# Rewriting the token stage of an eight-stage transformer kernel: three samples in flight, loads on SyncE

## The chip, the cores and the metric

The kernel runs on one core of a Trainium2 chip. It is one program, launched once. The metric is the device time of one execution in microseconds (us), and the profile is one execution of the same program recorded by the hardware profiler. Engines are named as in the profile: PE is TensorE (PEld its weight loads), DVE is VectorE, ACT is ScalarE, POOL is GpSimd, SP is SyncE. SPq and ACTq are DMA issues by SP and ACT.

## What is computed

The reference is a chain of four layers, each with attention and a feed-forward part, on 8 samples of 333 rows (256 image rows and 77 text rows) by 256 columns in float32. The change touches the first stage only, the token stage, which makes the 256 image rows of each sample:

```python
# x is (8, 64, 256, 4): sample, channel, position, head. Wq, Wk, Wv are (64, 64)
q, k, v = proj(Wq), proj(Wk), proj(Wv)      # each flattened to (8, 256, 4*64)
ew = exp(w_bias * local_mask)               # (256, 256), the same for all samples
ek = exp(k)
num = einsum('ts,nsd->ntd', ew, ek * v)
den = einsum('ts,nsd->ntd', ew, ek)
y = sigmoid(q) * num / den
h = y @ out_w + out_b + flatten(x)
h = (h - mean(h)) * rsqrt(var(h) + 1e-5) * ln_g + ln_b
```

The text rows are copied in as they are. The next stage is an attention with a relative position bias. It needs four weight matrices, and a bias table that the token stage computes by a small matmul, stores to DRAM (`skew_dram`), and loads again, skewed, into `a_bias`.

## The kernel before

All stages keep the samples in `core.h` (`h_stream` in the profile) in SBUF. PSUM has 8 banks of 128 x 512 float32. Between stages all engines meet at a barrier. `stage_tok` is the first stage. It loads constants, transposes the masked weights `ew_t` on PE, and projects sample 0. Then one body per engine runs once for each sample in a hardware loop (`Fori`, 7 passes) and a last time behind it. For each sample n, in PE's order, a body does this:

- the mix (L316): 4 matmuls of 512 columns with `ew_t`, of `ekv` of sample n (exp(k)*v beside exp(k));
- the projections (L306) of sample n+1: 8 matmuls of 256 columns with `tok_w_in`, contraction over 65 rows (64 channels and a row of ones for the bias), two to a bank;
- the transposes of y (L329): 4 of 128x128;
- the output projection (L337): 4 matmuls of 256 columns, and two more (L339) that add the bias `b_out` from one row.

ACT takes exp(k) (L361) and exp(-q) (L363) from PSUM, and copies the transposed y (L375). DVE copies x out of PSUM into `h_stream` (L407), multiplies exp(k) and v (L410), divides (L422, L426, L429), adds the input (L439), makes the statistics (L444, L449, L452), and normalises with gamma and beta (L455, L460, L465). GpSimd makes one power, 1/sqrt(var + eps) (L278). A matmul in float32 is two records in the trace: "x8" at L316 is four matmuls.

The order is fixed by the code. `Ring` hands the eight banks out in turn, and `claim` makes PE wait until the engine that used a bank before has drained it. `eq`, `ekv`, `y` and `hid` have one buffer each. In the loop PE starts the transposes of sample n only when DVE has finished y of sample n, and DVE and ACT drain the projections of sample n+1 only after that (`act.wait_ge(dve_drained, ...)`).

`RelativeWeights.load` issues the loads for the next stage: four weight matrices of 1 MB, `b_o`, and eight parts of `a_bias`. ACT calls it once, before its first exponential, and waits inside it for `table_stored`.

## Time and profile before

| what | us |
|---|---|
| median of 3 runs (3369.03 to 3383.21) | 3375.49 |
| the profiled execution, its own time | 3371.02 |
| its span, first to last instruction | 3369.2 |
| PE busy, share of the span | 2888.2 (86%) |
| DVE busy | 1677.3 (50%) |
| ACT busy | 1335.5 (40%) |
| POOL busy | 355.2 (11%) |
| mean granted TensorE clock, of full speed | 0.932 |

Times of an instruction are starts from the start of the span. The next stage's first DVE instruction starts at 205.68 us, so the token stage has 6% of the span. What comes behind it stands in the same order in both kernels, and a stage begins at a barrier.

### The profile page before, as it was taken

Reading aid. Unit: us, or ns where it says so; the run is one execution under the profiler, and the core shown is the slowest. Engines: PE = TensorE matmul, PEld = TensorE weight load, DVE = VectorE, ACT = ScalarE, POOL = GpSimd, SP = SyncE. Lnnn points to the kernel's source line nnn. Section 1 sums busy time; section 2 is a strip of 40 time slices with the busy share of each in tenths; the row PEclk is TensorE's granted clock in tenths of the full one; section 3 lists DMA queues with packets and bytes.
Section 4 is the critical chain, followed back from the end, with each engine's and each line's share of the span. In section 5 each row is a group of like instructions: output and inputs, shape, how many; then the busy total and the mean of one; then the engine's idle time right before and its main releaser. Section 6 shows DMA issues by size and latency. Waiting matters only on the chain. (4 is left out here: it accounts for less than half of the span.)

```text
span 3369.2 us, 48214 instructions
## 1 busy us (share of the span) xinstructions
PE 2888.2 (86%) x15152; PEld 1786.2 (53%) x15153; DVE 1677.3 (50%) x5173; ACT 1335.5 (40%) x3503; POOL 355.2 (11%) x381
## 2 busy tenths in 40 slices
PE   4879988898998699995888836799899996999978
PEld 2535555455554467673655614466577773444434
DVE  2545666665665222224777775444211113767663
ACT  1024444444443233333776702322222223656654
POOL 0000011100100000003120001032000003212102
PEclk9679999999999799997999968999899997989999
DMA  8059000000000611101000000330111111000001
GB/s 150 12 177 348 2 9 9 8 2 9 9 9 9 239 32 33 33 31 58 18 17 1 1 3 15 112 128 26 54 33 33 31 31 50 16 10 17 1 12 33
DMA packets 117598, 153.70 MB, mean 46 GB/s; under 512 B 12615, under 2 KB 102300, under 8 KB 116924
## 3 DMA queue, kind: packets, MB, share of 16 engines
q1 hardware_dynamic: 77099, 94.91, 8.6%
q10 hardware_dynamic: 31120, 34.85, 4.1%
q0 software_dynamic: 9216, 21.84, 2.1%
q8 instruction: 93, 1.52, 0.2%
q14 instruction: 70, 0.57, 0.1%
HBM read 80.30 MB, written 71.26 MB: 45 GB/s over the span
## 5 line engine op out<-in xcount | busy, mean ns | idle before, releaser
L838 ACT ACTIVATE a_s<-a_s,a_neg_max 128x333 f32<-128x333 f32 x384 | 216.7, 565 | 376.1 <-DVE a_neg_max L878 376.1
L2864 ACT ACTIVATE a_e<-psum_banks 128x999 f32<-128x999 f32 x256 | 252.4, 1003 | 125.5 <-PE psum_banks L2794 122.9
L2029 PE MATMUL psum_banks<-f_w_up,f2b_x_t 128*128 x784 | 243.1, 464 | 0.9 <-ACT f2b_x_t L2049 0.6
L878 DVE CUSTOM_DVE_ANT_0 a_s<-psum_banks,a_bias 128x333 f32<-128x333 f32 x384 | 178.3, 501 | 77.9 <-PE psum_banks L751 70.0
L1284 ACT ACTIVATE a_s<-a_s,a_neg_max 128x205 f32<-128x205 f32 (+2 forms) x384 | 192.9, 507 | 23.7 <-DVE a_neg_max L1323 23.7
L2908 DVE TENSOR_REDUCE a_den<-a_e 128x4 f32<-128x1332 f32 x96 | 147.0, 1537 | 93.5 <-ACT a_e L2864 93.3
L2073 ACT ACTIVATE f0b_hid_t<-psum_banks,f0b_b_up 128x128 f32<-128x128 f32 x392 | 106.7, 383 | 208.0 <-PE psum_banks L2017 208.0
L2029 PEld LDWEIGHTS psum_banks<-f_w_up,f2b_x_t 128*128 128x128 f32 x784 | 146.7, 192 | 75.4 <-issue 3.8
L2042 PE MATMUL psum_banks<-f_w_down,f0b_hid_t 128*128 x784 | 179.2, 382 | 3.1 <-ACT f0b_hid_t L2073 2.7
L2029 PE MATMUL psum_banks<-f_w_up,f0b_x_t 128*128 x392 | 178.2, 597 | 0.6 <-ACT f0b_x_t L2049 0.6
L762 PE MATMUL psum_banks<-ident,a_s 128*128 128x128 f32 (+1 forms) x1152 | 161.2, 276 | 15.9 <-ACT a_p_t L830 14.5
L1323 DVE CUSTOM_DVE_ANT_0 a_s<-psum_banks,a_band 128x205 f32<-128x205 f32 (+2 forms) x384 | 145.2, 428 | 55.6 <-PE psum_banks L1176 55.6
L762 PEld LDWEIGHTS psum_banks<-ident,a_s 128*128 128x128 f32 (+1 forms) x1152 | 137.3, 145 | 66.8 <-ACT a_p_t L830 24.0
L2794 PE MATMUL psum_banks<-a_k_t,a_q_plain_masked 32*128 32x333 f32 x768 | 164.6, 507 | 1.2 <-ACT a_e L2864 1.1
L2794 PE MATMUL psum_banks<-a_q_rot_masked,a_k_rot 32*128 32x333 f32 x768 | 162.7, 512 | 3.3 <-DVE a_q_rot_masked L2902 1.7
L751 PE MATMUL psum_banks<-a_k_t,a_q_t 64*128 64x333 f32 x768 | 163.3, 502 | 1.0 <-DVE a_k_t L899 1.0
L2095 DVE TENSOR_TENSOR f2b_hid<-psum_banks,f2b_silu 128x352 f32<-128x352 f32 x98 | 51.4, 525 | 225.6 <-PE psum_banks L2029 225.6
L2042 PEld LDWEIGHTS psum_banks<-f_w_down,f0b_hid_t 128*128 128x128 f32 x784 | 146.3, 192 | 22.3 <-issue 4.0
L1196 PE MATMUL psum_banks<-ident,a_s 128*128 128x128 f32 (+1 forms) x896 | 131.3, 282 | 30.7 <-DVE a_p_t L1340 16.8
L1196 PEld LDWEIGHTS psum_banks<-ident,a_s 128*128 128x128 f32 (+1 forms) x896 | 99.3, 144 | 72.7 <-DVE a_p_t L1340 24.0
L869 DVE TENSOR_SCALAR a_s<-a_s,a_inv_sum 128x333 f32<-128x333 f32 x384 | 133.9, 391 | 6.8
L2042 PE MATMUL psum_banks<-f_w_down,f2b_hid_t 128*128 x588 | 135.1, 379 | 1.0 <-ACT f2b_hid_t L2067 1.0
(394 smaller groups left out, 5231.9 us busy)
## 6 DMA issues: line engine op xcount, KB each, us to landing
x_rows_dram<-h_stream SPq DMA_DIRECT2D x1, 21504.0 KB, 65.1
y_rows_dram<-h_stream SPq DMA_DIRECT2D x1, 21504.0 KB, 128.0
f_w_up<-f_wgu_dram SPq DMA_DIRECT2D x8, 1408.0 KB, 12.3
f_w_up<-f_w_dram SPq DMA_DIRECT2D x8, 1024.0 KB, 9.6
f_w_down<-f_w_dram SPq DMA_DIRECT2D x8, 1024.0 KB, 11.0
f0b_x<-x_rows_dram ACTq DMA_DIRECT2D x49, 128.0 KB, 2.0
y_rows_dram<-f0b_y ACTq DMA_DIRECT2D x49, 128.0 KB, 1.7
f2b_x<-x_rows_dram ACTq DMA_DIRECT2D x49, 128.0 KB, 2.1
```

The costliest lines, as they stand in the source:

```text
L751: last = nc.tensor.matmul(psum[:, S_BANK + 2 * (f % 2) + x, 0:SEQ], q_t[rows, c, t * P:(t + 1) * P], k_t[rows, c, :], start=True, stop=True)
L762: last = nc.tensor.transpose(psum[0:ROWS[kt], T_BANK + t_bank.slot((g, x, kt)), t * P:(t + 1) * P], s[:, g % 2, x, t, kt * P:kt * P + ROWS ...
L838: last = nc.scalar.activation(part, part, ACT.Exp, bias=neg_max[:, g % 2, t, x:x + 1], scale=-1.0, accum_out=row_sum[:, g % 2, t, x:x + 1])
L878: last = nc.vector.tensor_tensor_reduce(out=s[:, g % 2, x, t, :], in0=psum[:, S_BANK + 2 * (f % 2) + x, 0:SEQ], in1=w.bias[:, 2 * c + x, o ...
L1196: last = nc.tensor.transpose(psum[0:ROWS[kt], b, at * P:(at + 1) * P], s[:, g % 3, strip, t, kt * P:kt * P + ROWS[kt]], ident[:, :])
L1284: nc.scalar.activation(part, part, ACT.Exp, bias=neg_max[:, g % 3, t, strip:strip + 1], scale=-1.0, accum_out=row_sum[:, t, at:at + 1]).th ...
L1323: nc.vector.tensor_tensor_reduce(out=s[:, g % 3, strip, t, lo:hi], in0=psum[:, S_BANK + strip, COLUMN[t]:COLUMN[t] + hi - lo], in1=band[:, ...
L2029: last = nc.tensor.matmul(psum[:, u, 0:HALF], x_t[:, k, :], plan.w_up[:, bass.ds(e, 1), k, u * HALF:(u + 1) * HALF].rearrange("p a f -> p ...
L2042: last = nc.tensor.matmul(psum[:, Y_BANK, 0:D], hid_t[:, c, :], plan.w_down[:, bass.ds(e, 1), c, :].rearrange("p a d -> p (a d)"), start=( ...
L2794: last = nc.tensor.matmul(psum[:, BANKS * (f % 2) + x - first, 0:SEQ], own, other, start=True, stop=True)
L2864: nc.scalar.activation(e[:, g % 2, first:first + BANKS, :], psum[:, b:b + BANKS, 0:SEQ], ACT.Exp, scale=SCALE).then_inc(scores_drained, 1)
L2908: nc.vector.tensor_reduce(den[:, t, quad * STRIPS:(quad + 1) * STRIPS], e[:, g % 2, first:first + STRIPS, :], AX.X, ALU.add).then_inc(summ ...
```

## The change

The hardware loops are gone. Each engine has its steps written out. In step g, PE projects sample g, transposes y of sample g-2, mixes sample g-1 and projects out sample g-2; DVE multiplies exp(k) and v of sample g, normalises sample g-3, divides sample g-1 and adds the input of sample g-2. Banks are fixed: 0 and 1 for the mix, 2 to 5 for the projections, 6 for the transposes, 7 for the output. `x`, `ekv`, `eq` and `hid` have two buffers. ACT's and DVE's operations are as wide as two banks (256 columns instead of 128). The copy of x to `h_stream` moves from DVE to ACT. The two bias matmuls L339 become an addition on GpSimd (L260), and GpSimd multiplies by gamma (L267) and adds beta (L270). The matrices `w_bias` and `mask` come transposed from the host, so that PE does not transpose them. `load_x(0)` is SP's second load. SP, not ACT, calls `load`, in fourteen parts, two behind each sample's projections; the last part is empty. In the diff, "..." inside a line stands for a long argument.

```diff
+    MIX_BANK, IN_BANK, T_BANK, OUT_BANK = 0, 2, 6, 7
+    STEPS = NS + 2
 SP
-                filled(sp, ins[-1], None)
-                sp.dma_start(xs[0:F, :, :], x[1:2, ...]).then_inc(x_loaded, 16)
-                with sp.Fori(0, NS - 2) as n:
-                    filled(sp, ins[-1], n)
-                    sp.dma_start(xs[0:F, :, :], x[bass.ds(n + 2, 1), ...]).then_inc(x_loaded, 16)
+                for n in range(NS - 1):
+                    sp.wait_ge(in_filled, LT * (n + 1))
+                    if n + 2 < NS:
+                        load_x(n + 2)
+                    for part in range(2 * n, 2 * n + 2):
+                        relative.load(sp, part)
 POOL
+                for g in range(STEPS + 1):
+                    if g < NS:
+                        pool.wait_ge(in_copied, LT * (g + 1))
+                        nc.gpsimd.tensor_tensor(core.h[:, g, 0:LT, :], core.h[:, g, 0:LT, :], b_out..., ALU.add)
+                    if g >= 3:
+                        pool.wait_ge(normed, LT * (n + 1))
+                        nc.gpsimd.tensor_tensor(part, part, gamma..., ALU.mult).then_inc(scaled, 1)
+                        pool.wait_ge(scaled, n + 1)
+                        nc.gpsimd.tensor_tensor(core.h[:, n, 0:LT, :], part, beta..., ALU.add).then_inc(shifted, 1)
+                    if 2 <= g < NS + 2:
+                        pool.wait_ge(var_ready, g - 1)
+                        nc.gpsimd.tensor_tensor(rstd[:, :], var_eps[:, :], core.minus_half[:, 0:LT], ALU.pow)
 PE
-                        nc.tensor.matmul(psum[:, b, 0:D], core.ones[:, :], b_out[:, :],
-                                         start=False, stop=True).then_inc(psum_filled, 1)
+                for g in range(STEPS):
+                    if g < NS:
+                        project(g)
+                    if g == 0:
+                        relative.fill_table(pe, T_BANK)
+                    if g >= 2:
+                        transpose_y(g - 2)
+                    if 1 <= g < NS + 1:
+                        mix(g - 1)
+                    if g >= 2:
+                        project_out(g - 2)
 ACT
-                act.wait_ge(setup_step, 4)
-                nc.scalar.activation(ew_t[:, :, :], psum[:, 0:LT, 0:IMG], ACT.Copy).then_inc(setup_step, 1)
-                relative.load(act)
+                def take_in(n, t):
+                    act.wait_ge(in_filled, LT * n + t + 1)
+                    if n >= 2:
+                        act.wait_ge(y_ready, LT * (n - 2) + t + 1)
+                    nc.scalar.activation(ekv[:, n % 2, t, 1, :, :], heads(t)[:, :, DH:2 * DH], ACT.Exp)
+                    nc.scalar.activation(stream(n, t)..., heads(t)[:, :, 3 * DH:4 * DH], ACT.Copy)
+                    nc.scalar.activation(eq[:, n % 2, t, :, :], heads(t)[:, :, 0:DH], ACT.Exp,
+                                         scale=-1.0).then_inc(in_copied, 1)
 DVE
+                for g in range(STEPS + 1):
+                    if g < NS:
+                        for t in range(LT):
+                            scale_values(g, t)
+                    if g >= 3:
+                        normalise(g - 3)
+                    if 1 <= g < NS + 1:
+                        for t in range(LT):
+                            divide(g - 1, t)
+                    if 2 <= g < NS + 2:
+                        add_input(g - 2)
```

On PE, in the body of one sample before (the mix of sample n is just done; `tok_in_drained` is DVE's count of projections drained, `tok_dve_drained` counts DVE's y among others):

```order
L306 MATMUL psum_banks<-tok_w_in,tok_x 128x256 [waits tok_in_drained]
L306 MATMUL psum_banks<-tok_w_in,tok_x 128x256
L325 REGISTER_ALU
L299 ISA [waits tok_dve_drained]
L329 MATMUL psum_banks<-ident,tok_y 128x128 [waits tok_act_drained]
L329 MATMUL psum_banks<-ident,tok_y 128x128
L333 REGISTER_ALU
L299 REGISTER_ALU [waits tok_act_drained]
L337 MATMUL psum_banks<-tok_w_out,tok_y_t 128x256 [waits tok_dve_drained]
L337 MATMUL psum_banks<-tok_w_out,tok_y_t 128x256
L339 MATMUL psum_banks<-tok_b_out,ones_row 128x256
```

and in one step of the changed kernel:

```order
L287 MATMUL psum_banks<-tok_w_in,tok_x 128x256 [waits tok_ekv_ready,tok_in_copied,tok_x_loaded_odd]
L287 MATMUL psum_banks<-tok_w_in,tok_x 128x256 x3
L309 MATMUL psum_banks<-ident,tok_y 128x128 [waits tok_y_t_ready,tok_y_ready]
L309 MATMUL psum_banks<-ident,tok_y 128x128 x3
L298 MATMUL psum_banks<-tok_ekv,tok_ew_t 128x512 [waits tok_y_ready,tok_ekv_ready]
L298 MATMUL psum_banks<-tok_ekv,tok_ew_t 128x512
L298 MATMUL psum_banks<-tok_ekv,tok_ew_t 128x512 [waits tok_y_ready]
L319 MATMUL psum_banks<-tok_w_out,tok_y_t 128x256 [waits tok_hid_ready,tok_y_t_ready]
L319 MATMUL psum_banks<-tok_w_out,tok_y_t 128x256 x3
```

A mix now stands between the transposes and the output projection, the y that is transposed is that of the sample two behind, and L339 is gone.

On SP, behind the constants, before (one load of x to each pass of the loop; ACT issues the rest):

```order
L260 DMA h_stream<-txt_dram 77x8x256 [waits tok_h_cleared]
L518 DMA skew_dram<-a_table 256x1x716 [waits a0_table_ready]
L264 DMA tok_x<-x_dram 64x1024 [waits tok_psum_filled]
L265 UNCONDITIONAL_BRANCH
L265 ISA
L267 ISA [waits tok_psum_filled]
L267 DMA tok_x<-x_dram 64x1024
```

and in the changed kernel (the first is the load of x of sample 2):

```order
L482 DMA skew_dram<-a_table 256x1x716 [waits a0_table_ready]
L227 DMA tok_x<-x_dram 64x1024 [waits tok_in_filled]
L491 DMA a_w_q<-a_wq_dram 128x2048
L491 DMA a_w_k<-a_wk_dram 128x2048
L227 DMA tok_x<-x_dram 64x1024 [waits tok_in_filled]
L491 DMA a_w_v<-a_wv_dram 128x2048
L491 DMA a_w_o<-a_wo_dram 128x2048
L227 DMA tok_x<-x_dram 64x1024 [waits tok_in_filled]
L493 DMA a_b_o<-a_bo_dram 128x256
L499 DMA a_bias<-skew_dram 16x16x589 [waits a0_table_stored]
```

Each load of x now stands behind the two parts of the next stage's loads that were issued a step earlier, in the same queue.

## Rows read from the trace of the kernel before

**Rows 1.** The page's first line.

```profile
span 3369.2 us, 48214 instructions
```

**Rows 2.** Windows: length, busy us (xcount) of PE, PEld, DVE, ACT, POOL, clock, DMA, GB/s.

```profile
16.00:45.00 29.00, 7.21 (x16) 5.19 (x16) 0.00 (x0) 0.52 (x1) 0.00 (x0) 1.00 1.01 217
45.00:64.00 19.00, 15.69 (x44) 9.65 (x45) 10.17 (x27) 3.48 (x18) 0.00 (x0) 1.00 1.06 118
64.00:205.60 141.60, 112.85 (x261) 66.65 (x259) 77.97 (x190) 13.39 (x62) 5.61 (x8) 0.65 0.13 21
```

**Rows 3.** Timeline of the start: start us, us, engine, line; idle before and its releaser.

```profile
9.35 2.59 PE L537 MATMUL psum_banks<-a_onehot,a_emb 32*32 32x512 f32 x4 [9.35 <-DMA a_emb<-a_rel_emb_dram]
...
16.57 7.21 PE L306 MATMUL psum_banks<-tok_w_in,tok_x 65*128 65x256 f32 x16 [0.69 <-ACT tok_ew_t L354]
...
23.95 21.15 ACTq L531 DMA_DIRECT2D a_bias<-skew_dram  x8
45.15 0.28 ACT L361 ACTIVATE tok_ekv<-psum_banks 128x128 f32<-128x128 f32 x1 [28.63 <-issue]
...
47.50 6.53 PE L316 MATMUL psum_banks<-tok_ekv,tok_ew_t 128*128 128x512 f32 x8 [23.71 <-DVE tok_ekv L410]
```

**Rows 4.** Timeline of one later sample, 167 to 186 us.

```profile
167.80 0.41 DVE L422 SCALAR_TENSOR_TENSOR tok_den<-tok_eq,psum_banks 128x256 f32<-128x256 f32 x1
167.83 3.88 PE L306 MATMUL psum_banks<-tok_w_in,tok_x 65*128 65x256 f32 x16
...
170.38 0.41 DVE L422 SCALAR_TENSOR_TENSOR tok_den<-tok_eq,psum_banks 128x256 f32<-128x256 f32 x1
...
173.15 0.28 ACT L361 ACTIVATE tok_ekv<-psum_banks 128x128 f32<-128x128 f32 x1 [16.81 <-DVE tok_y L429]
173.16 0.72 PEld L329 LDWEIGHTS psum_banks<-ident,tok_y 128*128 128x128 f32 x4 [1.75 <-issue]
173.16 1.11 PE L329 MATMUL psum_banks<-ident,tok_y 128*128 128x128 f32 x4 [1.46 <-DVE tok_y L429]
...
175.29 2.07 PE L337 MATMUL psum_banks<-tok_w_out,tok_y_t 128*128 128x256 f32 x4 [1.02 <-ACT tok_y_t L375]
...
177.29 1.22 PE L339 MATMUL psum_banks<-tok_b_out,ones_row 1*128 1x256 f32 x2
...
182.27 0.75 DVE L444 BATCH_NORM_STATS2 tok_stats<-tok_hid 128x6 f32<-128x256 f32 x2
...
184.40 0.74 DVE L455 TENSOR_SCALAR tok_hid<-tok_hid,tok_moments,tok_rstd 128x256 f32<-128x256 f32 x2 [0.82 <-POOL tok_rstd L278]
...
185.96 0.76 DVE L465 TENSOR_TENSOR h_stream<-tok_hid,tok_beta 128x256 f32 x2
```

**Rows 5.** Timeline of the first pass, PE at full rate.

```profile
53.87 3.88 PE L306 MATMUL psum_banks<-tok_w_in,tok_x 65*128 65x256 f32 x16
...
57.59 0.60 PE L329 MATMUL psum_banks<-ident,tok_y 128*128 128x128 f32 x4
...
59.00 1.13 PE L337 MATMUL psum_banks<-tok_w_out,tok_y_t 128*128 128x256 f32 x4 [0.81 <-ACT tok_y_t L375]
...
62.36 3.70 PE L316 MATMUL psum_banks<-tok_ekv,tok_ew_t 128*128 128x512 f32 x8
```

**Rows 6.** Windows of the second and third sample, columns as in rows 2.

```profile
72.50:87.40 14.90, 14.34 (x32) 9.51 (x32) 2.60 (x10) 2.53 (x10) 0.00 (x0) 0.50 0.35 48
87.40:90.40 3.00, 3.00 (x5) 1.43 (x5) 1.77 (x7) 0.00 (x0) 0.70 (x1) 0.50 0.00 0
90.40:96.40 6.00, 6.00 (x21) 4.54 (x20) 5.83 (x11) 0.00 (x0) 0.00 (x0) 0.97 0.00 0
```

**Rows 7.** Timeline: the issue of a load of x, and PE's wait for it.

```profile
57.94 0.50 SPq L267 DMA_DIRECT2D tok_x<-x_dram  x1
...
72.51 7.21 PE L306 MATMUL psum_banks<-tok_w_in,tok_x 65*128 65x256 f32 x16 [6.45 <-DMA tok_x<-x_dram]
```

**Rows 8.** Lines by form: instruction xcount, busy us, mean ns.

```profile
L439 DVE TENSOR_TENSOR tok_hid<-psum_banks,h_stream 128x256 f32<-128x256 f32 x16 | 6.8, 425 | 46.4 <-PE psum_banks L339 46.4
L375 ACT ACTIVATE tok_y_t<-psum_banks 128x256 f32<-128x256 f32 x16 | 6.0, 450 | 17.6 <-PE psum_banks L329 17.5
L675 POOL TENSOR_TENSOR h_stream<-h_stream,a_b_o 128x512 f32<-128x512 f32 x2 | 2.5, 1266 | 2.4 <-DVE a_xn L169 2.4
```

**Rows 9.** DMA issues: transfer, queue, count, KB each, median us to landing.

```profile
a_bias<-skew_dram ACTq DMA_DIRECT2D x8, 589.0 KB, 36.4
...
skew_dram<-a_table SPq DMA_DIRECT2D x1, 716.0 KB, 9.3
```

**Rows 10.** Timeline: the next stage's first DVE instruction.

```profile
205.68 1.08 DVE L148 BATCH_NORM_STATS2 a_stats<-h_stream 128x6 f32<-128x256 f32 x3 [0.85 <-PEq L118]
```

More of the change, by code:

```diff
@@ L228, in filled @@
-        def filled(engine, name, n, more=True):
-            if n is None:
-                engine.wait_ge(psum_filled, ins.index(name) + 1)
-            else:
-                skipped = IN_N if not more and name[0] in ("yt", "out") else 0
-                engine.wait_ge(psum_filled, n * ring.n + (IN_N + ring.filled(name) - skipped))
-        def passes(engine, body):
-            with engine.Fori(0, NS - 1) as n:
-                body(engine, n, True)
-            body(engine, NS - 1, False)
-        STEP_N = 6 * LT
@@ L302, in project_in @@
-                def project_in(name, n):
-                    t, hp = name[1:]
-                    b = ring.bank(name) if n is None else claim(name, n)
-                    for j in range(2):
-                        last = nc.tensor.matmul(psum[:, b, j * D:(j + 1) * D], xs[:, t * P:(t + 1) * P, 2 * hp + j],
-                                                w_in[:, :], start=True, stop=True)
-                    last.then_inc(psum_filled, 1)
-                def one_pass(pe, n, more):
-                    pe.wait_ge(in_drained, n * IN_N + IN_N)
+                        if n:
+                            pe.wait_ge(in_copied, LT * (n - 1) + t + 1)
+                            pe.wait_ge(ekv_ready, LT * (n - 1) + t + 1)
@@ L313, in one_pass, with mix @@
+                        for hd in range(H):
+                            last = nc.tensor.matmul(
+                                psum[:, IN_BANK + 2 * t + hd // 2, hd % 2 * D:(hd % 2 + 1) * D],
+                                xs[:, n % 2, t * P:(t + 1) * P, hd], w_in[:, :], start=True, stop=True)
+                        last.then_inc(in_filled, 1)
+                def mix(n):
+                    pe.wait_ge(ekv_ready, LT * (n + 1))
                     for t in range(LT):
-                        b = claim(("mix", t), n)
+                        if n:
+                            pe.wait_ge(y_ready, LT * (n - 1) + t + 1)
@@ L342, in _ @@
[L342 to L345 removed]
+                            last = nc.tensor.matmul(psum[:, OUT_BANK, t * D:(t + 1) * D], y_t[:, c, t * P:(t + 1) * P],
+                                                    w_out[:, c, :], start=(c == 0), stop=(c == DK - 1))
+                    last.then_inc(out_filled, 1)
+                pe.wait_ge(in_loaded, 16)
+                pe.wait_ge(ones_ready, 2)
@@ L461, in one_pass @@
-                    done += LT
-                    dve.wait_ge(step, base + done)
-                    assert done == STEP_N
-                    for t in range(LT):
-                        nc.vector.tensor_tensor(stream(n, t), hid[:, t, :], beta[:, :], ALU.add)
-                for name in ins:
-                    drain_in(name, None)
-                passes(dve, one_pass)
+                        part = hid[:, n % 2, t, :]
+                        nc.vector.tensor_scalar(part, part, moments[:, t, 0:1], rstd[:, t:t + 1], ALU.subtract,
+                                                ALU.mult).then_inc(normed, 1)
```

306 lines of the change are left out of this document (131 added, 175 removed).

## Prediction, before the changed kernel ran

> **What bounds the kernel now.** I read the page's span first [rows 1], then the windows of the token stage, then its timeline. The stage ends where the next one's first DVE instruction starts, at 205.7 us [rows 10]. Nothing behind that barrier is changed, so only these 205.7 us can give. The windows cut them in three [rows 2]. From 16 to 45 us PE is busy 7.2 of 29 us and DVE not at all: the engines wait for ACT. The timeline says why [rows 3]: ACT issues the next stage's loads, and the last eight of them alone take 21.2 us. Its first exponential comes at 45.15 us, although the projections that it reads were started at 16.57. From 64 to 205.6 us PE is busy 113 of 142 us, but at a mean clock of 0.65. The first mix starts at 47.5 us [rows 3], so the eight samples cost (205.7 - 47.5) / 8 = 19.8 us each in the mean.
>
> In a sample [rows 4] PE projects, then waits 1.46 us for y, transposes, waits 1.02 us for ACT's copy, and projects out. ACT waits 16.8 us until y is finished. PE is thus nearly always busy, and its length depends on its clock. At the high level a sample's groups take 3.7 (L306, from its start to the next group's), 0.6 (L329), 2 x 1.1 (L337) and 3.7 us (L316) [rows 5]. At the low level they take 7.2 [rows 7], 1.1, 2 x 2.0 and some 6.7 (together 18.8, drains left out), and the two bias groups 1.15 each more [rows 3, 4]. The clock column shows what happens [rows 6]: after the pause before 72.5 us it is 0.50 through 14.9 us in which PE is busy 14.3, and still 0.50 in the first 3 us of the mix, then 0.97. So the projections at the low level do not bring the clock up and the mix does, and the waits around y are followed by the low level again. (Before 64 us the column reads 1.00 although L306 takes the same 7.21 us as at 0.50 [rows 3, 7]. There I go by the durations.)
>
> **The change, part by part.** I add up the new stage on PE's line.
>
> Start. The loads of w_in and x are SP's first two instead of the second and ninth. All eleven had landed at 9.35 us [rows 3]; two should have by some 5 us (bounds 3 and 9.35). The transposes of w_bias are gone. Projecting sample 0 at the low level takes 7.2, the table 2.6, projecting sample 1 another 7.2, the first mix 6.5 [rows 3]: 5.2 + 7.2 + 2.6 + 7.2 + 6.5 = 28.7 us. The exponential of the weights lies beside the second projection: DVE and ACT need some 2.5 us behind the first. In the queue of SP, the store of the table (ready at some 16 us) stands ahead of x of sample 2, and ahead of that nothing: 16.2 + 9.3 [rows 9] and about 1.5 for x is 27 us, hidden by 1.7 us only. If it landed later, each us is a us, and PE would have paused.
>
> Six full steps (2 to 7). PE's groups at the high level are 3.7 + 0.6 + 3.5 + 2.1 = 9.9 us [rows 5] (a little under the rows' sum, since the end of a group is drain that the next one covers). L339 is gone: 2 groups, 1.2 us each at the low level [rows 4]. What lies beside it: DVE needs two divisions of 2.6 us (167.80 to 170.38 [rows 4]), two products of 0.43 [rows 8], the normalising 0.74, the addition of 512 columns (0.7 to 0.85, from twice 0.425 [rows 8]) and statistics of 1.4, together 9.0. ACT needs six operations of at most 0.45 [rows 8] and one of 0.6, so 3.3. GpSimd needs three operations like L675 of 1.27 [rows 8] and a power of 0.7, so 4.5. All are under 9.9, and every wait across engines has slack: y is finished 1.7 us into the next step, and the transposes come 3.7 us into it; the copy of y has the mix as cover. DVE has the least room (0.9 us). If its sum were 1 us longer, a step would be 10, not 9.9. Six steps are 59.4, which ends at 88.1 us.
>
> Tail. Step 8 has no projection: wait for y 1.7, then 0.6 + 3.5 + 2.1 = 7.9. Step 9: the division of the last sample runs its 5.2 us in the open, then transposes, ACT's copy and output, 6.2 behind step 8. Then addition 0.8, statistics 1.4, power 0.8, normalising 0.8, gamma and beta on GpSimd 2 x 1.3, with the hand-overs 6.9. End: 88.1 + 7.9 + 6.2 + 6.9 = 109.1, and 0.85 for the barrier [rows 10]: 110 us.
>
> GpSimd's operations are the one place where the change pays: before, gamma and beta were 2 x 0.76 on DVE [rows 4], now 2 x 1.27. In the steps that is hidden, in the tail it costs 1.1 us. The Trainium skill (GPSIMD Engine Reference, 4.1 Engine selection) advises against it: an elementwise operation of two inputs is about twice as slow on GpSimd. By that rule, as an estimate, the two would take 3.0 us instead of the row's 2.5, and the end would come 0.5 us later.
>
> The loads on SP. Each issue holds SP, which has nothing else to do but x. ACT's 28.6 us [rows 3] are saved in full: before, they stood on the path. The load of x of sample n+2 is issued 3.7 us into step n and wanted 16 us later. The nearest row is the load that PE waited for at 72.5 us [rows 7]: it was issued at 57.94 and used at 72.51, 14.6 us later, with `a_bias` parts in flight. So it fits, by 1.5 us. The other bound is a whole count: from 16 us on the DMA engines had 29 x 1.01 + 19 x 1.06 + 141.6 x 0.13 = 68 us of work [rows 2]. All but the last three `a_bias` parts (589 KB at 118 GB/s, 5 us each [rows 2, 9]) stand ahead of the last x, so it lands at 16 + 68 - 15 = 69 us, and PE wants it at 78. The last `a_bias` lands near 90, before the next stage.
>
> **The sum.** 205.7 - 110 = 95.7 us less. Made against the profiled execution's own 3371.0 us, that is 3275.3. That execution lies 4.5 us under the median of the runs, so the forecast is 3280 us, 2.8% faster.
>
> **The rivals.**
>
> Clock. (a) It falls in some of the steps. What speaks for it: PE's work between two mixes (output, projection, transposes) is of the kind that did not bring the clock up [rows 6]. What speaks against: in the first pass the high level held from the projections at 53.9 through a wait of 0.8 us and the outputs to the next mix at 62.4 us [rows 5], and now the waits are gone. A step in which it falls costs 4.0 + 7.0 + 1.1 + 3.0 of mix at the low level and 1.9 at the high one = 17.0, which is 7.1 more. Two to four such steps give 3294 to 3308. The Trainium skill (TensorE: Matmul & The Clock Gate, "A second HAM failure mode: psum-queue depth-cycling") has the rule for this case: PE idling briefly and often between groups makes the clock swing between its two levels. (b) It stays low throughout. Six steps of 18.8 instead of 9.9, and two short ones longer by the same rule, end the stage at 166 us: 3336.
>
> Late x. If a load of x in the same queue as two `a_bias` parts takes as long as these did, 36.4 us [rows 9], two steps last 3.7 + 36.4, so one 20 us, from sample 3 to 7: 5 x 10 = 50 us more, 3330. Half of that lateness gives some 3290 to 3300. For it: the slack is 1.5 us by one count. Against: those 36 us were queueing behind eight parts issued at once, and now two are issued per step.
>
> Slower than before. The same mechanism ends there if x lands so late that the stage grows by 113 us beyond my sum (96 lost and 17 for 0.5%): 22.6 us for each of the five steps, steps of 32.5, a landing of 61 us. The slowest median in the rows is 36.4. From that point only the kernel is slower, 3392 or more.
>
> The change doesn't do what it says: that would be DVE or ACT bound by the chain of one sample although three are in flight. A chain of y to transposes that PE waits for as before would leave 18.8 us a step, which is 3336 again, and it would show in waits of PE, not in its clock.
>
> **How the numbers follow.** Forecast 0.60 (3269 to 3291: the start 2 us earlier or 4 later, steps of 9.7 to 10.8, the runs' spread). Clock falls in some steps 0.17. Low throughout, or bound by a chain, 0.09. x late by half 0.08, in full 0.03. Faster than 3269, by a clock that is high before the first mix (it would save up to 10 us), 0.02. Slower than before 0.01. The range 3269 to 3312 leaves out the two last, the full lateness and the low clock. A measurement of this kernel can tell 0.5% (17 us) from no change. All cases but the last save at least 35 us, so faster has 0.97, same 0.02 (for a mixture of the two rivals), slower 0.01.
>
> **What would show it.** Right: the next stage's first DVE instruction near 110 us; the first exponential near 9 us; 16 records of L287 (the projections) in 3.9 us in steps 2 to 7, a clock above 0.9 in the windows from 35 to 88 us, no wait of PE over 0.5 us; DVE busy near 9 of each 9.9 us. Wrong: L287 in 7.2 us after step 2 (clock); PE waiting for `tok_x` (late loads); PE waiting for `tok_y` or `tok_y_t` (chain); GpSimd's operations far above 1.27 us, with DVE waiting for them.

## The result, and the profile after

| what | before | after |
|---|---|---|
| median in the comparison, us | 3378.30 (4 runs) | 3278.37 (4 runs) |
| ratio, with its 95% interval | | 0.971 (0.968 to 0.975) |
| the profiled execution, its own time | 3371.02 | 3289.52 |
| its span | 3369.2 | 3286.6 |
| its token stage, up to the next stage's first DVE instruction | 205.68 | 111.89 |
| what lies behind the token stage | 3163.5 | 3174.7 |

The median is 2 us under the forecast, and the token stage ended 1.9 us behind the 110 of the forecast. The profiled execution is the slowest of the four. Its 11 us more behind the token stage are no effect of the change: in the eleven kernels run below, whose code behind the stage is the same, that part takes 3162 to 3173 us. So I compare stages by their own end. The total moves by up to 18 us between executions of one kernel, and the two profiled executions of the changed kernel ended the stage at 111.9 and 113.5 us (control, below).

The timeline of PE in the changed kernel (start us, us, engine, line; in brackets the idle time before and who ended it):

```profile
5.27 7.19 PE L287 MATMUL psum_banks<-tok_w_in,tok_x 65*128 65x256 f32 x16 [5.27 <-DMA tok_x<-x_dram]
...
14.90 7.22 PE L287 MATMUL psum_banks<-tok_w_in,tok_x 65*128 65x256 f32 x16
21.91 5.12 PE L298 MATMUL psum_banks<-tok_ekv,tok_ew_t 128*128 128x512 f32 x8
27.31 4.11 PE L287 MATMUL psum_banks<-tok_w_in,tok_x 65*128 65x256 f32 x16 [0.27 <-DMA tok_x<-x_dram]
31.25 0.60 PE L309 MATMUL psum_banks<-ident,tok_y 128*128 128x128 f32 x4
31.69 3.60 PE L298 MATMUL psum_banks<-tok_ekv,tok_ew_t 128*128 128x512 f32 x8
35.13 1.89 PE L319 MATMUL psum_banks<-tok_w_out,tok_y_t 128*128 128x256 f32 x8
36.85 3.90 PE L287 MATMUL psum_banks<-tok_w_in,tok_x 65*128 65x256 f32 x16
...
46.19 3.90 PE L287 MATMUL psum_banks<-tok_w_in,tok_x 65*128 65x256 f32 x16
...
55.52 3.89 PE L287 MATMUL psum_banks<-tok_w_in,tok_x 65*128 65x256 f32 x16
...
67.21 5.66 PE L287 MATMUL psum_banks<-tok_w_in,tok_x 65*128 65x256 f32 x16 [2.19 <-DMA tok_x<-x_dram]
72.66 1.06 PE L309 MATMUL psum_banks<-ident,tok_y 128*128 128x128 f32 x4
73.51 4.93 PE L298 MATMUL psum_banks<-tok_ekv,tok_ew_t 128*128 128x512 f32 x8
...
80.00 3.90 PE L287 MATMUL psum_banks<-tok_w_in,tok_x 65*128 65x256 f32 x16
...
91.89 0.66 PE L309 MATMUL psum_banks<-ident,tok_y 128*128 128x128 f32 x4 [2.39 <-DVE tok_y L390]
92.38 5.30 PE L298 MATMUL psum_banks<-tok_ekv,tok_ew_t 128*128 128x512 f32 x8
...
101.88 1.99 PE L319 MATMUL psum_banks<-tok_w_out,tok_y_t 128*128 128x256 f32 x8 [0.69 <-ACT tok_y_t L368]
```

Read it against [rows 3 to 5]. The first projection starts at 5.27 instead of 16.57, the first mix at 21.91 instead of 47.50. Then the pattern is regular: projections, transposes, mix and output in 3.9, 0.6, 3.6 and 1.9 us, with no wait for y or its copy. They make 9.33 us from start to start (the distance of 36.85, 46.19 and 55.52), less than the sum of the durations, because the next group starts while the last results of a group still drain. One break is in it: at 67.21 PE had waited 2.19 us for x of sample 6, and behind the pause about half of the projections, the transposes and part of the mix ran at the low clock. PE then waits again only in the tail, where no projection covers the divisions.

Two windows of the same stretch (columns as in rows 2), and the next stage's first DVE instruction, the counterpart of [rows 10]:

```profile
48.00:58.00 10.00, 10.00 (x40) 7.84 (x40) 9.52 (x18) 2.77 (x9) 4.49 (x4) 1.00 1.06 110
68.00:78.00 10.00, 10.00 (x27) 6.70 (x26) 5.05 (x12) 2.39 (x7) 4.16 (x4) 0.66 1.06 132
```

```profile
111.89 0.75 DVE L148 BATCH_NORM_STATS2 a_stats<-h_stream 128x6 f32<-128x256 f32 x2 [3.63 <-PEq L118]
```

PE is busy all the time, at full clock, where it had 113 of 142 us at 0.65 [rows 2]. But DVE is busy 9.52 of 10 us, where I had summed 9.0 of 9.9. A piece of the timeline with DVE and POOL shows what I had left out:

```profile
41.80 1.27 POOL L260 TENSOR_TENSOR h_stream<-h_stream,tok_b_out 128x512 f32<-128x512 f32 x1 [0.22 <-ACT tok_eq L353]
...
42.10 1.45 DVE L414 TENSOR_SCALAR tok_hid<-tok_hid,tok_moments,tok_rstd 128x256 f32<-128x256 f32 x2
...
43.46 0.41 DVE L385 SCALAR_TENSOR_TENSOR tok_den<-tok_eq,psum_banks 128x256 f32<-128x256 f32 x1
43.62 1.27 POOL L267 TENSOR_TENSOR tok_hid<-tok_hid,tok_gamma 128x512 f32<-128x512 f32 x1 [0.55 <-DVE tok_hid L414]
43.91 1.75 DVE L388 RECIPROCAL tok_den<-tok_den 128x256 f32<-128x256 f32 x1
...
53.06 0.41 DVE L385 SCALAR_TENSOR_TENSOR tok_den<-tok_eq,psum_banks 128x256 f32<-128x256 f32 x1
```

The pair of normalising operations (L414) takes 1.45 us where it took 0.74 [rows 4], and it is the one that runs beside GpSimd's bias addition (L260). The division at 43.91 runs beside gamma (L267) and takes its usual 1.75. DVE comes back to the same operation (L385) after 9.60 us, 43.46 to 53.06, while PE's step is 9.33: DVE already loses a little on PE in every step, and only the time by which y is early hides it.

### The profile page after: what moved, and what is told of

It reads as the page before. It is cut to its first block and busy times, and to the rows that moved or that the text cites. A ratio compares the mean times of both kernels' runs of the same rounds, so it can differ in the third digit from the quotient of the medians.

```text
span 3286.6 us, 47668 instructions
## 1 busy us (share of the span) xinstructions
PE 2849.6 (87%) x15116; PEld 1773.0 (54%) x15117; DVE 1661.9 (51%) x5085; ACT 1335.7 (41%) x3478; POOL 385.9 (12%) x405
## 3 DMA queue, kind: packets, MB, share of 16 engines
q1 hardware_dynamic: 80137, 104.19, 10.6%
## 5 line engine op out<-in xcount | busy, mean ns | idle before, releaser
L1252 ACT ACTIVATE a_s<-a_s,a_neg_max 128x205 f32<-128x205 f32 (+2 forms) x384 | 193.0, 508 | 23.7 <-DVE a_neg_max L1291 23.7
L2010 PEld LDWEIGHTS psum_banks<-f_w_down,f0b_hid_t 128*128 128x128 f32 x784 | 146.5, 192 | 22.5 <-issue 4.4
```

What stands on the lines that cost most here:

```text
L1252: nc.scalar.activation(part, part, ACT.Exp, bias=neg_max[:, g % 3, t, strip:strip + 1], scale=-1.0, accum_out=row_sum[:, t, at:at + 1]).th ...
L2010: last = nc.tensor.matmul(psum[:, Y_BANK, 0:D], hid_t[:, c, :], plan.w_down[:, bass.ds(e, 1), c, :].rearrange("p a d -> p (a d)"), start=( ...
```

## The experiments

Four questions were open: what the 94 us are made of, what the late x costs, whether GpSimd slows DVE, and what holds or drops PE's clock. The stage ends are starts of the next stage's first DVE instruction in each kernel's profile, so each comes from one execution. Each ratio is to the kernel before in the same series of runs, whose median was 3378.30, 3370.75, 3375.18 or 3370.07 us, so medians of different rows do not compare to the microsecond.

| kernel | stage end | median, us (runs) | ratio to before, interval |
|---|---|---|---|
| before | 205.7 | 3378.30 (4) | |
| after | 111.9 | 3278.37 (4) | 0.971 (0.968 to 0.975) |
| before_sp | 179.8 | 3349.08 (4) | 0.994 (0.992 to 0.996) |
| two_flight | 161.1 | 3330.06 (4) | 0.987 (0.985 to 0.990) |
| act_loads | 128.1 | 3294.61 (1) | |
| three_x | 108.2 | 3274.83 (4) | 0.972 (0.969 to 0.974) |
| bias_late | 106.7 | 3279.97 (4) | 0.971 (0.969 to 0.973) |
| pe_bias | 120.5 | 3286.70 (1) | |
| dve_ln | 115.5 | 3284.04 (1) | |
| warm | 103.6 | 3274.18 (1) | |
| control (after, again) | 113.5 | 3282.68 (5) | 0.973 (0.970 to 0.975) |
| best | 102.0 | 3271.88 (5) | 0.970 (0.969 to 0.972) |
| best_filled | 98.7 | 3269.89 (5) | 0.970 (0.968 to 0.972) |

### What the 94 us are made of

**before_sp**: the kernel before, but SP, with its loop written out, issues the loads for the next stage, in parts, and ACT none.

```diff
-                with sp.Fori(0, NS - 2) as n:
+                for part in range(2):
+                    relative.load(sp, part)
+                for n in range(NS - 2):
...
+                    for part in range(2 * n + 2, 2 * n + 4):
+                        relative.load(sp, part)
...
-                relative.load(act)
```

> One part of the change alone in the kernel before: SP issues the next stage's loads in fourteen parts, two behind each load of x, with SP's loop written out; all else is as before. Theory A (the gain adds up from parts: the loads 28.6 us less what else is late at 19 us, the rest from the overlap and the clock): first exponential near 19 us and not 45, stage end 205.7 - 26 = 180 us (175 to 185). Theory B (the time is in the order of the samples, and a freed ACT only waits elsewhere, or x comes late in the shared queue): end above 190 us.

It ended at 179.8 us, as theory A had it, with the first mix at 25.02 instead of 47.50. So ACT's issue of the loads cost 25.9 us on the path of the old order, some 3 less than the 28.6 us that it lasted. Of these, 22.5 lie ahead of the first mix. The other 3.4 lie behind it, where PE's wait of 6.45 us for x [rows 7] is gone too.

**act_loads**: the changed kernel, but the fourteen parts go back to ACT, ahead of its first exponential of x.

```diff
-                    for part in range(2 * n, 2 * n + 2):
-                        relative.load(sp, part)
...
+                        for part in range(14):
+                            relative.load(act, part)
```

> One thing undone in the changed kernel: ACT issues the next stage's loads again, all at once, behind its exponential of the weights (they can't stand earlier, since the table that they read is made behind sample 0), and SP only loads x. Theory A (their issue was on the path of the kernel before for its whole length, and was 28.6 us): ACT comes to sample 1 near 45 us and not at 18.7, the stage ends 26 to 29 us later, at 138 to 141 us. Theory B (with three samples in flight most of the issue is covered): less than 15 us later, under 127 us.

128.1 us: 16.2 more than the changed kernel, between the two expectations. ACT reaches its next exponential at 41.09 us, so the stall is there as before (timeline of act_loads):

```profile
29.63 11.40 ACTq L499 DMA_DIRECT2D a_bias<-skew_dram  x8
41.09 0.38 ACT L348 ACTIVATE tok_ekv<-psum_banks 128x256 f32<-128x256 f32 x1 [24.73 <-issue]
...
42.62 7.18 PE L285 MATMUL psum_banks<-tok_w_in,tok_x 65*128 65x256 f32 x16 [16.03 <-DVE tok_ekv L378]
```

The eight bias issues take 11.4 us here and 21.2 in [rows 3]. PE waits 16.0 us instead of 23.7. And with all loads issued by 41 us, no x is late later, which gives back the break at 67 us. Against three_x (below), which has no such break either, the difference is 19.9 us. Moving a queue's work is thus worth what the order around it leaves exposed: 25.9 us in the old order and 16.2 in the new one.

**two_flight**: the changed kernel with its loads, banks, widths and GpSimd work, but mix, transposes and output of the same sample in one step.

```diff
-                        transpose_y(g - 2)
-                    if 1 <= g < NS + 1:
...
-                        project_out(g - 2)
+                        mix(g - 1)
...
+                        transpose_y(g - 1)
+                        project_out(g - 1)
```

> One thing differs from the changed kernel: in each step PE mixes, transposes and projects out the same sample (g-1), and DVE normalises sample g-2, so two samples are in flight and PE waits for y in every step, as in the kernel before; widths, banks, GpSimd and the loads are as in the changed kernel. By rows, a step is 3.7 + 3.5 + a wait of 3.5 + 0.6 + 0.7 + 2.1 = 14.1 us with the clock at its high level, and up to 22 us with it low. Theory A (depth gives most of the gain, by the wait and by the clock which falls behind each wait): clock 0.5 in a part of each step, steps of 16 to 20 us, stage end 150 to 175 us. Theory B (most of the gain is in the wider operations, the dropped bias matmuls and the loads): steps of at most 12 us, end under 125 us.

161.1 us, theory A. One step of it, in PE's timeline:

```profile
53.39 4.04 PE L287 MATMUL psum_banks<-tok_w_in,tok_x 65*128 65x256 f32 x16
57.27 3.60 PE L298 MATMUL psum_banks<-tok_ekv,tok_ew_t 128*128 128x512 f32 x8
65.43 1.11 PE L309 MATMUL psum_banks<-ident,tok_y 128*128 128x128 f32 x4 [4.56 <-DVE tok_y L388]
67.23 3.75 PE L319 MATMUL psum_banks<-tok_w_out,tok_y_t 128*128 128x256 f32 x8 [0.69 <-ACT tok_y_t L366]
70.80 3.88 PE L287 MATMUL psum_banks<-tok_w_in,tok_x 65*128 65x256 f32 x16
```

This step is 17.4 us, the others 17.1 to 17.7. Against 9.33 it has 5.25 us of waits for y and its copy, and 2.4 us of transposes and output at the low clock behind them. So the accounts are: loads off ACT 25.9 us (205.7 to 179.8); wider operations on ACT and DVE, bias and weight transposes off PE and an earlier first load 18.7 (to 161.1); the third sample in flight 49.2 (to 111.9). More than half of the gain comes from the depth. The split depends on the order in which the parts are undone: taken out of the whole change, the loads are worth 16.2 us and not 25.9, and the depth is worth 52.9 against three_x, where no x is late. The 18.7 us were not split further.

### The late x

**three_x**: a third buffer and semaphore for x; the load of sample n+3 is issued where that of n+2 was.

```diff
-        xs = sb("x", [F + 1, 2, IMG, H])
+        xs = sb("x", [F + 1, 3, IMG, H])
...
+                load_x(2)
...
-                    if n + 2 < NS:
-                        load_x(n + 2)
+                    if n + 3 < NS:
+                        load_x(n + 3)
```

> One thing differs from the changed kernel: x has three buffers and three semaphores, x of sample 2 is loaded with the constants, and x of sample n+3 is loaded when sample n is projected, so each load stands one batch of the next stage's loads further ahead in SP's queue. The stage end is the start of the next stage's first DVE instruction, 111.9 us in the changed kernel. Theory A (late x, and the clock falls because PE then pauses): the waits of PE for x before samples 2 and 6 go, the projections of sample 6 take 3.9 us and not 7.2, and the stage ends at 104 to 105 us, 7 to 8 less. Theory B (the clock falls of itself in one of the steps, with or without the wait): a projection of 7.2 us in another step, end 107 to 110 us.

108.2 us, 3.7 less, so theory A was right in the mechanism but not in the end (104 to 105). PE waits for no x, and every step is 9.33 us, the sixth and seventh too:

```profile
64.25 3.90 PE L288 MATMUL psum_banks<-tok_w_in,tok_x 65*128 65x256 f32 x16
...
73.59 3.89 PE L288 MATMUL psum_banks<-tok_w_in,tok_x 65*128 65x256 f32 x16
...
86.49 0.66 PE L310 MATMUL psum_banks<-ident,tok_y 128*128 128x128 f32 x4 [3.41 <-DVE tok_y L391]
```

That the break was the kernel's and not one execution's was tested by **control**, the changed kernel once more:

> The changed kernel itself, beside the two after it. Its stage ends at 111.9 us in its profile; a second execution tells how firm that is. Theory A (the late x of sample 6 and the low clock behind it are of the kernel): 110 to 113 again, with a wait of PE for tok_x before one of the last samples. Theory B (they were of that one execution): no such wait and an end near 104 to 105. Time 3273 to 3284.

It has the same break, longer by the clock (all sixteen records at the low level), and ends at 113.5 us, half a microsecond above theory A:

```profile
50.12 0.47 SPq L227 DMA_DIRECT2D tok_x<-x_dram  x1
...
67.30 7.21 PE L287 MATMUL psum_banks<-tok_w_in,tok_x 65*128 65x256 f32 x16 [2.27 <-DMA tok_x<-x_dram]
```

The load of that x was issued at 50.12 in both, 17.1 us before its use. The break cost 5.8 us in the changed kernel (two steps, 55.52 to 80.00, took 24.48 instead of 18.66 us; some 2.3 are the wait and 3.5 the low clock) and 7.3 in control. three_x removes it, yet gains only 3.7. PE is 6.4 us ahead at the projections of sample 7 (73.59 against 80.00) and loses 2.7 of them in the tail: it waits 3.41 us for y where it had waited 2.39, then 1.88 where it had waited 1.13, and the last output projection runs mostly at the low level (3.68 instead of 1.99 us). The longer waits are DVE's backlog. DVE's first operation on the mix (timeline of three_x) shows it:

```profile
42.86 0.41 DVE L386 SCALAR_TENSOR_TENSOR tok_den<-tok_eq,psum_banks 128x256 f32<-128x256 f32 x1
...
81.21 0.41 DVE L386 SCALAR_TENSOR_TENSOR tok_den<-tok_eq,psum_banks 128x256 f32<-128x256 f32 x1
```

Four steps in 38.35 us are 9.59 each, against PE's 9.33. So y, ready 1.2 us before its transposes at 49.32, is ready only 0.5 us before those at 77.32. DVE was already the slower engine; with eight samples its backlog reaches PE only in the tail. In the changed kernel the break had let DVE catch up.

### What slows DVE

**bias_late**: three_x, with GpSimd's bias addition behind gamma and beta instead of ahead of them.

```diff
-                    if g < NS:
-                        pool.wait_ge(in_copied, LT * (g + 1))
-                        nc.gpsimd.tensor_tensor(core.h[:, g, 0:LT, :], core.h[:, g, 0:LT, :],
...
+                    if g < NS:
+                        pool.wait_ge(in_copied, LT * (g + 1))
+                        nc.gpsimd.tensor_tensor(core.h[:, g, 0:LT, :], core.h[:, g, 0:LT, :],
...
                     if 2 <= g < NS + 2:
                         pool.wait_ge(var_ready, g - 1)
```

> Against three_x (three buffers for x), whose stage ends at 108.2 us: GpSimd's addition of the output bias to a sample's input is moved behind its gamma and beta of the same step, so that it no longer starts when DVE has written the input and goes on to the normalising. Theory A (the two engines hold each other up: with that addition running, DVE's two normalising operations took 1.45 to 1.68 us a pair, and 0.74 in the kernel before, where GpSimd was idle): the pair is back near 0.8 us, DVE is busy 8.6 to 8.9 of each 9.33 us instead of 9.5 of 10, and PE's waits for y in the tail (3.41 and 1.88 us) shrink by 1 to 3 us in all, stage end 105 to 107. Theory B (DVE's normalising is slow by what it reads, or by another cause of its own): the pair stays at 1.4 us or more and the end at 108 +- 0.5. If the addition now falls beside another DVE operation that is held up as well, that operation shows it and the end stays.

The lines of DVE, 30 to 76 us, first of three_x, then of bias_late (instruction xcount, busy us, mean ns):

```profile
L415 DVE TENSOR_SCALAR tok_hid<-tok_hid,tok_moments,tok_rstd 128x256 f32<-128x256 f32 x8 | 6.5, 848 | 0.3 <-POOL tok_rstd L276 0.3
```

```profile
L415 DVE TENSOR_SCALAR tok_hid<-tok_hid,tok_moments,tok_rstd 128x256 f32<-128x256 f32 x8 | 2.9, 408 | 0.0
```

The same instruction, 848 and 408 ns, and nothing changed but what GpSimd does beside it. Theory A holds: DVE is busy 8.90 of 10 us instead of 9.55 (windows 48 to 58 us), it keeps PE's pace of 9.33 us a step, and the stage ends at 106.7. The tail's waits moved otherwise than I expected. The first is 1.89 instead of 3.41 us, and behind it the mix stays at the high clock (3.60 instead of 5.29 us). The second is longer, 2.83 instead of 1.88. Moving this operation is worth only 1.5 us, since in the steps DVE's backlog had not yet reached PE. The total could not show it: 3279.97 us, with 3173 behind the stage, is within the spread.

The Trainium skill (GPSIMD Engine Reference, 1 Specifications) has the rule: GpSimd shares its SBUF interfaces with VectorE, and contends with VectorE's instructions in a 2-port perf mode or with two SBUF inputs. The rows show such contention for the normalising (848 against 408 ns); which of the two conditions this operation meets, with one tensor input and that in SBUF, no row shows. They agree as well where the rule sees no contention: in bias_late the operation on L386, which has one of its two inputs in PSUM, starts at 82.49 beside the addition that GpSimd started at 82.43, and keeps its 0.41 us.

**dve_ln**: three_x, with gamma and beta back on DVE, four operations of 256 columns.

```diff
-                        nc.gpsimd.tensor_tensor(part, part, gamma[:, :].unsqueeze(1).broadcast_to([P, LT, D]),
...
-                        nc.gpsimd.tensor_tensor(core.h[:, n, 0:LT, :], part,
...
+                        nc.vector.tensor_tensor(part, part, gamma[:, :], ALU.mult).then_inc(scaled, 1)
...
+                        nc.vector.tensor_tensor(stream(n, t), hid[:, n % 2, t, :], beta[:, :], ALU.add).then_inc(shifted, 1)
```

> Against three_x (end 108.2 us): gamma and beta go back from GpSimd to DVE, four operations of 256 columns that took 2 x 0.76 us in the kernel before. Theory A (DVE has no room for them: its busy time is 9.5 of each 10 us): steps of 10.3 to 11 us, PE waits for y in each, the end at 108.2 + 6 x 1.2 and 1 less in the tail = 113 to 117, and beyond 120 if PE's new waits bring the clock down. Theory B (GpSimd's operations hold DVE up about as much as they relieve it): the other DVE operations get shorter, steps stay near 9.5 and the end at 107 to 110.

115.5 us, theory A. DVE becomes the bound. After two full steps its backlog reaches PE, and from transposes to transposes a step is 11.2 us (the mix at 72.34 also fell to the low clock, 5.30 us):

```profile
60.67 0.65 PE L302 MATMUL psum_banks<-ident,tok_y 128*128 128x128 f32 x4 [1.64 <-DVE tok_y L383]
...
71.85 0.66 PE L302 MATMUL psum_banks<-ident,tok_y 128*128 128x128 f32 x4 [1.63 <-DVE tok_y L383]
```

GpSimd's slower operations (1.27 us for what takes DVE 0.76) thus save 7.3 us, and the normalising is as slow here as in three_x (848 ns), since the bias addition still runs beside it.

**pe_bias**: three_x, with the bias on PE (a row of ones by `b_out`, two matmuls of 256 columns) and no addition on GpSimd.

```diff
-                                                    w_out[:, c, :], start=(c == 0), stop=(c == DK - 1))
+                                                    w_out[:, c, :], start=(c == 0), stop=False)
+                        last = nc.tensor.matmul(psum[:, OUT_BANK, t * D:(t + 1) * D], core.ones[:, :], b_out[0:1, :],
+                                                start=False, stop=True)
```

> Against three_x (end 108.2 us): the output bias goes back to TensorE, as two matmuls of one row of ones by 256 columns behind the output projections, and GpSimd's addition is gone. At the high clock the two groups should cost about half of their low-clock time, 0.6 us each, on PE's line. Theory A (a step is bound by PE's own sum): steps of 10.3 to 10.6 us instead of 9.33, the normalising back at 0.8 us a pair, and the end near 108.2 + 8 x 1.1 - 2 = 113 to 117. Theory B (DVE, not PE, sets the step): steps stay within 0.3 us of 9.33 and the end at 106 to 109. Theory C (groups with one row bring the clock down): L287 at 7 us in several steps and an end beyond 125.

120.5 us. Theory A was right in kind and too small in size: steps are 11.1 us, not 10.3 to 10.6. The two groups hold PE's line 0.63 us each, and output and projections, broken up by them, take 0.5 us more:

```profile
36.05 0.69 PE L319 MATMUL psum_banks<-tok_b_out,ones_row 1*128 1x256 f32 x2
36.67 1.13 PE L317 MATMUL psum_banks<-tok_w_out,tok_y_t 128*128 128x256 f32 x4
37.73 0.69 PE L319 MATMUL psum_banks<-tok_b_out,ones_row 1*128 1x256 f32 x2
38.36 4.11 PE L285 MATMUL psum_banks<-tok_w_in,tok_x 65*128 65x256 f32 x16
```

The clock also fell in one step (L285 5.28, the mix 5.34 at 71.6 us), with no wait of PE ahead of it. So the steps of three_x go by PE's own line, without a wait, as long as the time by which y is early lasts. PE's line, given 1.3 us of work, gets 1.8 longer. DVE's round, given 1.5 us of work in dve_ln, grows from 9.59 to 11.2, and then PE waits for it.

### The clock of PE

**warm**: three_x, with three matmuls of 128 rows by 512 columns of ones (`filler`) ahead of the first projection.

```diff
+                pe.wait_ge(filler_ready, 1)
+                for _ in range(3):
+                    nc.tensor.matmul(psum[:, OUT_BANK, :], filler[:, 0:P], filler[:, :], start=True, stop=True)
```

> Against three_x (end 108.2 us, both first projections at the low level, 7.2 us each, first mix 5.7): three matmuls of 128 rows by 512 columns of float32 ones, into a bank that nothing reads yet, stand ahead of the first projection while x is on its way. They compute nothing of the output. Theory A (work on all 128 rows, like the mix, raises the clock, and what holds it afterwards is that PE does not pause for long): the projection of sample 0 or at least of sample 1 takes near 3.9 us, the first mix 4 to 5, the end comes 4 to 9 us earlier, 99 to 104. Theory B (the clock needs such work for longer than three matmuls, or the projections of 65 rows let it fall again): L287 stays at 7.2 us for both and the end is 108 to 110, later if the three matmuls end behind x's landing.

103.6 us, 4.6 less than three_x, theory A:

```profile
1.46 5.28 PE L327 MATMUL psum_banks<-tok_filler 128*128 128x512 f32 x6 [1.46 <-DVE tok_filler L378]
...
6.57 3.88 PE L289 MATMUL psum_banks<-tok_w_in,tok_x 65*128 65x256 f32 x16
...
11.70 6.15 PE L289 MATMUL psum_banks<-tok_w_in,tok_x 65*128 65x256 f32 x16
17.65 4.80 PE L300 MATMUL psum_banks<-tok_ekv,tok_ew_t 128*128 128x512 f32 x8
```

Sample 0 starts 1.8 us later (6.57 instead of 4.78) and is projected in 3.88 instead of 7.19 us. The clock then fell within the projection of sample 1.

**best** is warm and bias_late together:

> The changed kernel with three buffers for x, the bias addition behind gamma and beta, and three fillers ahead of the first projection. Each was seen alone: 111.9 to 108.2, 108.2 to 106.7, 108.2 to 103.6. Theory A (they add up, since they act on the steps' waits, on DVE and on the start): end at 101.5 to 102.5, time 9 to 10 us under the control, some 3268 where the control has 3278. Theory B (DVE's backlog in the tail absorbs what the start gives): end at 103 to 104.

102.0 us: the two add up (1.5 and 4.6 less than 108.2 would be 102.1). The later bias addition is worth 1.6 us here too (103.6 to 102.0), which speaks against chance in the 1.5 of bias_late. **best_filled** has four more such matmuls:

```diff
                     if g == 0:
                         relative.fill_table(pe, T_BANK)
+                        nc.tensor.matmul(psum[:, MIX_BANK, :], filler[:, 0:P], filler[:, :], start=True, stop=True)
+                    if g >= NS:
+                        pe.wait_ge(in_copied, LT * NS)
+                        pe.wait_ge(ekv_ready, LT * NS)
+                        for _ in range(g - NS + 1):
+                            nc.tensor.matmul(psum[:, IN_BANK, :], filler[:, 0:P], filler[:, :], start=True, stop=True)
```

> best with four more fillers of 128 rows by 512 columns: one behind the table, ahead of the projection of sample 1, where the clock fell at some 14 us (L289's sixteen took 6.15 us instead of 3.9), one ahead of the transposes of step 9, two ahead of those of step 10, where PE waits 1.9 and 2.8 us for y and then works at the low level (transposes 1.11 instead of 0.66, output 3.78 instead of 1.89). Theory A (the clock falls when PE's work on all 128 rows has been away or PE has paused for some us, and a filler of 0.9 us is enough to hold it): projection 1 in 3.9 to 4.5, first mix near 4, the last output projection in 1.9; 2.5 us less at the start, less the filler's 0.9, and 2.3 less in the tail: end at 97.5 to 100. Theory B (one filler doesn't hold it): the fillers cost what they take where PE doesn't wait, 0.9 to 1.8, and the end is at 102 to 104.

```profile
11.99 1.13 PE L335 MATMUL psum_banks<-tok_filler 128*128 128x512 f32 x2
12.95 3.88 PE L289 MATMUL psum_banks<-tok_w_in,tok_x 65*128 65x256 f32 x16
16.67 3.60 PE L300 MATMUL psum_banks<-tok_ekv,tok_ew_t 128*128 128x512 f32 x8
...
83.96 1.88 PE L340 MATMUL psum_banks<-tok_filler 128*128 128x512 f32 x4
86.94 0.66 PE L311 MATMUL psum_banks<-ident,tok_y 128*128 128x128 f32 x4 [1.11 <-DVE tok_y L402]
88.29 3.17 PE L321 MATMUL psum_banks<-tok_w_out,tok_y_t 128*128 128x256 f32 x8 [0.69 <-ACT tok_y_t L379]
```

98.7 us, theory A. At the start one filler of 1 us brings the second projection from 6.15 to 3.88 and the first mix from 4.80 to 3.60. In the tail it holds the clock for the transposes, but only part of the last output projection (3.17 instead of 3.78; I had expected 1.9). This is the lowest stage end of all, 13.1 us under the changed kernel's. In the runs beside it the control's median is 3282.68 (3271.07 to 3289.05), best_filled's 3269.89 (3263.84 to 3273.63): 12.8 us or 0.4% lower, with ranges that just overlap. The stage ends of the two profiles (113.5 and 98.7) differ by 14.7.

## Why the prediction was right, and where its steps were not

The forecast of 3280 us and the sign held, and the mechanism is the one forecast: the stage, PE's line at the high clock, three samples in flight. The stage came out at 111.9 instead of 110 because errors of both signs nearly cancelled, and that is luck. So is the match of the total to 2 us, since the four executions lie between 3273.41 and 3289.52.

- **Start, 28.7 us.** Measured 27.3. PE started at 5.27 (5.2 forecast; the upper bound of 9.35 was the landing of one load, `a_emb`, and not of all eleven), and projections, table and second projection took what the old rows say. The first mix took 5.1 us instead of 6.5. x of sample 2 was expected at 27 and landed at 27.3, so the hiding by 1.7 us was in fact a wait of 0.27.
- **Steps of 9.9 us: mis-sized.** They are 9.33 us. Each group's duration holds a drain that the next group covers, and I took off only a part of it. From start to start the groups are 3.73, 0.44, 3.43 and 1.73. The term was 3.4 us too long in six steps.
- **"So it fits, by 1.5 us": this step failed.** The load of x of sample 6 was 2.2 us late. I took a landing of 14.6 us from one row [rows 7], where ACT and not SP had issued the `a_bias` parts, and room of 16. The landing was 17.1 and the room 14.9, since shorter steps also want the data sooner. By the count of bytes I had the last x at 69 against 78. It landed at 78.3, 18.9 us behind its issue at 59.45. PE wanted it at 80.00 and had it, but only because of the break: with steps of 9.33 us PE would have wanted it at 74.2. So both of the last loads were too late for these steps, and the first one's wait hid the second's. With the low clock behind the wait, the six steps took 62.2 us instead of 59.4. My rival for late x had five late steps by 10 us. It was one step, by 5.8.
- **"DVE has the least room (0.9 us)": this step failed too.** I took the normalising from a row in which GpSimd was idle. The pair took 1.45 to 1.68 us, not 0.74. DVE's round is 9.6 us and not 9.0. By 9.52 busy of 10 us some 9.1 of it are operations; the rest are hand-overs, which my sum left out. That is more than PE's 9.33, so DVE had no room at all. The steps did not grow only because y was 1.2 us early at the start and lost a quarter of a microsecond per step; three_x shows the lag in the tail.
- **Tail, 21.0 us and 0.85.** Measured 22.4 from the end of the sixth step. The wait for y was 2.39 instead of 1.7, and the mix behind it took 5.30 us, since the clock had fallen. Against that, the last sample's output came 4.5 us behind step 8's, not 6.2.
- **GpSimd.** 1.264 to 1.266 us an operation against the forecast 1.27, in the steps hidden. The Trainium skill (GPSIMD Engine Reference, 4.1 Engine selection), with its factor of about two against this placement, agrees in kind: here it is 1.27 to 0.76, 1.7 times. Placing them there was still right by 7.3 us (dve_ln), since DVE had no room. (The 1.1 us that I put on them in the tail are 1.0 by the rows.)
- **"ACT's 28.6 us are saved in full": not so.** before_sp shows 25.9 in the old order, act_loads 16.2 in the new one. The sum was not hurt, because it adds up the new line and doesn't subtract this number.
- **The clock rivals.** It did not fall in an undisturbed step of the changed kernel, three_x, bias_late, warm or best, but once in pe_bias without a wait. It fell behind the late x, and in the tail. The chain rival is what two_flight is, at 17.1 to 17.7 us a step. I had priced it at 18.8 and 3336 us; its measured median is 3330.

Of what I listed under "what would show it", the first exponential at 9.14 us, the records of L287 at 3.9 to 4.1 us in five of six steps, and GpSimd's times came out. "No wait of PE over 0.5 us" and the clock above 0.9 in every window did not (0.66 from 68 to 78 us).

## What to carry to other kernels

When a chain of y, transposes, copy and output crosses three engines, one more sample in flight is worth more than any move of single operations: 49 of 94 us here, two thirds of it as waits and most of the rest as the clock that the waits cost. After such a change, sum the new line again with everything shorter: a load's room shrinks with the step, and the second-busiest engine may already be the slower one, which PE's steps do not show until its backlog arrives. Take a duration of an operation only from a row whose neighbours on the other engines are those that it will have.

## What the runs showed of the hardware beside what I expected

- **GpSimd and DVE.** Beside a GpSimd addition with two operands in SBUF, one of DVE's two normalising operations takes up to 1.35 us instead of 0.41. In the changed kernel the pair ends 0.48 us behind GpSimd's operation (43.55 and 43.07), as in three_x (52.53 and 52.05). That fits an operation that waits for the other engine's to end better than one that runs on at a shared rate. Divisions and operations with an input in PSUM kept their times.
- **Clock.** The first projection, over 65 rows, runs at the high level (2.4 GHz, 3.88 us) behind the fillers of 128 rows, and at the low one (1.2 GHz, 7.19) without them. (At the start the clock column reads 1.00 for both, so these levels go by the durations.) The three fillers delay it by 1.8 us, and the stage still ends 4.6 us earlier. Pauses of 2.2 to 3.4 us, behind a late x or in the tail, were followed by the low level each time. Shorter ones went both ways: in dve_ln the mix behind a wait of 1.64 us took 3.60 us, and the next, behind 1.63 us, 5.30. In pe_bias the clock fell with no pause. What exactly holds the clock in the steps was not isolated.
- **Issuing the same loads does not always take the same time.** Eight issues of `a_bias` held ACT for 21.2 us in [rows 3] and for 11.4 in act_loads. I did not test what sets the difference.
